# Expert stage of a decoder block: earlier turning of the last tile, and the down weights' scaling moved from GpSimd to ScalarE

### What does this kernel compute?

```python
router = xf @ gate_w.T
probs = jax.nn.softmax(router.astype(jnp.float32), axis=1).astype(x.dtype)
top_p, top_i = jax.lax.top_k(probs, TOPK)
combine = jnp.zeros((n, E), dtype=x.dtype).at[jnp.arange(n)[:, None], top_i].set(top_p)
h1 = jnp.einsum('nc,efc->enf', xf, expert_fc1)
h2 = jnp.einsum('nc,efc->enf', xf, expert_fc2)
h = jax.nn.silu(h1) * h2
out_e = jnp.einsum('enf,ecf->enc', h, expert_proj)
y = jnp.einsum('ne,enc->nc', combine, out_e)
s1 = xf @ shared_fc1.T
s2 = xf @ shared_fc2.T
shared = jax.nn.silu(s1) * s2 @ shared_proj.T
y = y + jax.nn.sigmoid(xf @ shared_gate_w.T) * shared
...
x = _layernorm(x + ffn(x), axis=-1)
```

### Which lines change?

The low part of each group of down weights was made by two operations on GpSimd, a multiplication by 64 in place and a subtraction; now ScalarE multiplies in place (`down_scale`) and GpSimd only subtracts. ScalarE's work on groups 2, 3 and 4 moves from ahead of tile 0's first activation to behind its activations 1, 2 and 3. GpSimd's softmax product of the last attention unit now stands ahead of group 0's subtraction. At the end, a group of a tile is turned as soon as the chunks that it consists of are there; tile 7's group 0 is turned and split right behind its last up projection, ahead of the last step; and tile 6's residual and normalisation (`finish`) stand behind the split of tile 7's group 1, and no longer ahead of that of group 0.

```diff
--- before.py
+++ after.py
@@ -1822,7 +1822,7 @@
         turned = [pj[0], pj[1], pj[2], vb, ptb]
 
         up_hi, up_lo = sig("up_hi", 2), sig("up_lo", 2)
-        s_dhi, s_dlo, s_wr = sem("w3_down_hi"), sem("w3_down_lo"), sem("wr_done")
+        s_dsc, s_dhi, s_dlo, s_wr = sem("w3_down_scaled"), sem("w3_down_hi"), sem("w3_down_lo"), sem("wr_done")
         s_xT, s_xh, s_xl, s_lg = sem("x3T"), sem("x3_hi"), sem("x3_lo"), sem("logits")
         s_mx, s_e, s_z, s_ze, s_gate, s_zero = (sem("soft_in"), sem("soft_exp"), sem("gate_in"), sem("gate_exp"),
                                                 sem("gates_done"), sem("zero3"))
@@ -2068,7 +2068,7 @@
                     i.then_inc(up_ready.sem, 1)
 
                 def turn3(t, g):
-                    h_done.wait(pe, t, NC3)
+                    h_done.wait(pe, t, min(NC3, -(-4 * (g + 1) * P // FC)))
                     two_before(pe, lo_done, t, g, NG3)
                     for j in range(min(4, NB3 - 4 * g)):
                         b = 4 * g + j
@@ -2115,8 +2115,10 @@
                             pe.wait_ge(s_xl, 5)
                             logits([NT - 1], ptb, D)
                         if tb is not None:
-                            if c < NG3:
+                            if c < NG3 and (t is not None or c > 0):
                                 turn3(tb, c)
+                            if c == NC3 - 1 and t is not None and t.reg is None and t.off == NT - 1:
+                                turn3(t, 0)
                             if c > 0:
                                 down(tb, c - 1)
                         if first and (t.off, c) == (1, 1):
@@ -2217,11 +2219,16 @@
                     act.wait_ge(s_xT, i + 1)
                     act.activation(x3h[:, :, x_part(i)], x_bank(i), ACT.Copy).then_inc(s_xh, 1)
 
+                def down_scale(g):
+                    act.wait_ge(ew.down_loaded, 16 * NG3)
+                    w = draw[:, 4 * g * D:min(4 * g + 4, NB3) * D]
+                    act.activation(w, w, ACT.Copy, scale=WS).then_inc(s_dsc, 1)
+
                 def down_high(g):
-                    act.wait_ge(ew.down_loaded, 16 * NG3)
+                    act.wait_ge(s_dsc, g + 1)
                     b, m = 4 * g, min(4, NB3 - 4 * g)
-                    act.activation(wdh[:, b:b + m].rearrange("p n c -> p (n c)"), draw[:, b * D:(b + m) * D], ACT.Copy,
-                                   scale=WS).then_inc(s_dhi, 1)
+                    act.activation(wdh[:, b:b + m].rearrange("p n c -> p (n c)"), draw[:, b * D:(b + m) * D],
+                                   ACT.Copy).then_inc(s_dhi, 1)
 
                 def gate_exps(i):
                     t = gate_tiles[i]
@@ -2232,16 +2239,16 @@
                 x_high(0)
                 x_high(1)
                 copy_p(LAST.before())
-                down_high(0)
                 sub_done.wait(act, LAST, 1)
                 act.activation(sc[:, LAST.parity], sc[:, LAST.parity], ACT.Exp, scale=QSCALE).then_inc(exp_done.sem, 1)
                 x_high(2)
                 x_high(3)
+                down_scale(0)
+                down_high(0)
+                down_scale(1)
+                gate_exps(0)
                 down_high(1)
-                gate_exps(0)
                 copy_p(LAST)
-                for g in range(2, NG3):
-                    down_high(g)
 
                 def silu(t, c):
                     up_ready.wait(act, t, c + 1)
@@ -2258,8 +2265,13 @@
                     for c in range(NC3):
                         if t is not None:
                             silu(t, c)
-                        if tb is not None and c < NG3:
+                        if t is not None and t.reg is None and t.off == 0 and 2 <= c + 1 < NG3:
+                            down_scale(c + 1)
+                            down_high(c + 1)
+                        if tb is not None and c < NG3 and (t is not None or c > 0):
                             high(tb, c)
+                        if t is not None and t.reg is None and (t.off, c) == (NT - 1, NC3 - 1):
+                            high(t, 0)
                         if t is not None and t.reg is None and (t.off, c) == (1, 5):
                             x_high(4)
                         if t is not None and t.reg is None and (t.off, c) == (2, 1):
@@ -2322,12 +2334,10 @@
                     b, m = 4 * g, min(4, NB3 - 4 * g)
                     pool.wait_ge(s_dhi, g + 1)
                     hi, lo = (w[:, b:b + m].rearrange("p n c -> p (n c)") for w in (wdh, wdl))
-                    w = draw[:, b * D:(b + m) * D]
-                    ch(pool.tensor_scalar(w, w, WS, None, ALU.mult))
-                    pool.tensor_tensor(lo, w, hi, ALU.subtract).then_inc(s_dlo, 1)
-
+                    pool.tensor_tensor(lo, draw[:, b * D:(b + m) * D], hi, ALU.subtract).then_inc(s_dlo, 1)
+
+                unit(LAST.before(), LAST, None, None)
                 down_low(0)
-                unit(LAST.before(), LAST, None, None)
                 pool.memset(h3[:, :, FF:], 0.0).then_inc(s_zero, 1)
                 for g in range(1, NG3 - 1):
                     down_low(g)
@@ -2567,8 +2577,12 @@
                             gate_top(1)
                         if first and (t.off, c) == (2, 3):
                             gate_out(1)
-                        if tb is not None and c < NG3:
+                        if tb is not None and c < NG3 and (t is not None or c > 0):
                             low(tb, c)
+                        if first and (t.off, c) == (NT - 1, NC3 - 1):
+                            low(t, 0)
+                        if t is None and c == 1:
+                            finish(Tile(NT - 2))
                         if first and (t.off, c) == (1, 2):
                             add_products(REST, y[:] if DONE else tile_row(Tile(NT - 1)))
                             tile_sums(Tile(NT - 1))
@@ -2576,7 +2590,7 @@
                             tile_out(Tile(NT - 1))
                     if first and t.off == 1:
                         x_low(4)
-                    if tb is not None:
+                    if tb is not None and not (first and t.off == NT - 1):
                         finish(tb)
 
                 skewed_tiles(v, front)
```

### Where does the old version spend its time?

The page is one execution under the profiler, slowest core; times in us unless marked ns, Lnnn a source line. Parts: engine busy times, 40 slices in busy tenths (PEclk is TensorE's granted clock), DMA queues, the critical chain, the costliest instruction groups (busy, mean ns, idle before and its releaser), DMA issues.

```text
span 837.7 us, 19162 instructions
## 1 busy us (share of the span) xinstructions
PE 714.3 (85%) x6950; PEld 478.1 (57%) x6950; DVE 663.0 (79%) x1275; ACT 516.0 (62%) x1531; POOL 394.3 (47%) x433
## 2 busy tenths in 40 slices
PE   3699788899597953787789999999999869999996
PEld 1255355566274742444556666666666547777775
DVE  5979789699878886599999999999999984544343
ACT  4499665666159738767668778777778532422221
POOL 1944364336545466777645555556555661000000
PEclk9999899999778985899999999999999899999999
DMA  6021101510583400333300000000003000000000
GB/s 212 9 70 20 36 11 20 99 24 12 116 269 74 131 27 0 101 102 120 139 2 1 2 0 0 0 0 0 2 2 108 2 0 2 13 8 7 6 7 13
DMA packets 59271, 36.98 MB, mean 44 GB/s; under 512 B 41184, under 2 KB 50240, under 8 KB 59200
## 3 DMA queue, kind: packets, MB, share of 16 engines
q1 hardware_dynamic: 59200, 36.03, 15.3%
HBM read 30.99 MB, written 5.03 MB: 43 GB/s over the span
## 4 chain that ended last, share of the span: by engine, by line
PE 33%; DVE 14%; ACT 6%; issue 4%; POOL 2%; DVEq 0%; ACTq 0%; POOLq 0%
PE scb L1964 3%; PE pv L1984 3%; PE ptb L2091 3%; PE vb L1939 3%; PE ptb L1991 3%; PE pjC L1939 3%; ACT qT L2164 3%; PE scb L2091 3%; PE pjB L1939 2%; ACT kT L2164 2%; PE pjA L2066 2%; PE pjC L2066 2%; PE ptb L1974 2%; PE vb L2066 2%; PE pjB L2066 2%
## 5 line engine op out<-in xcount | busy, mean ns | idle before, releaser
L2294 POOL TENSOR_TENSOR rq<-rq,mhalf 128x4 f32<-128x4 f32 x96 | 110.9, 1155 | 7.5
L1232 POOL TENSOR_TENSOR acc<-acc,far 128x488 f32<-128x488 f32 x54 | 57.9, 1074 | 90.7 <-DVE acc L1397 90.6
L1397 DVE SCALAR_TENSOR_TENSOR acc<-ring,cw,acc 128x504 f32<-128x504 f32 x108 | 79.0, 733 | 16.8 <-ACT far L1016 15.5
L2312 POOL TENSOR_TENSOR sc<-sc,rc 128x512 f32<-128x512 f32 x32 | 33.4, 1043 | 76.3 <-DVE rc L2402 76.3
L723 PE MATMUL ring<-region 128*128 128x512 f16 (+1 forms) x156 | 52.7, 352 | 19.0 <-DVE acc L1397 15.4
L1015 ACT ACTIVATE acc<-ring,cw 128x512 f32<-128x512 f32 x54 | 36.9, 684 | 44.4 <-PE ring L725 43.5
L2342 POOL TENSOR_TENSOR gs_xq<-gs_xq,spare 128x1 f32<-128x1 f32 x8 | 1.5, 191 | 125.0 <-DVE gs_xq L2549 125.0
L724 PE MATMUL ring<-region 128*128 128x512 f16 (+1 forms) x156 | 52.8, 351 | 0.0
L725 PE MATMUL ring<-region 128*128 128x512 f16 (+1 forms) x156 | 52.7, 351 | 0.0
L2164 ACT ACTIVATE qT<-pjA,prm 128x512 f32<-128x512 f32 x32 | 24.9, 778 | 38.0 <-PE pjA L1953 38.0
L1964 PEld LDWEIGHTS scb<-kT,qT 128*64 128x64 f32 x1024 | 32.5, 138 | 24.5 <-ACT kT L2164 21.1
(11 more groups left out here) (363 smaller groups left out, 2285.4 us busy)
## 6 DMA issues: line engine op xcount, KB each, us to landing
region<-in_w SPq DMA_DIRECT2D x8, 512.0 KB, 4.8
region<-in_wproj SPq DMA_DIRECT2D x8, 512.0 KB, 4.6
region<-in_wu SPq DMA_DIRECT2D x4, 704.0 KB, 6.3
gs_xq<-in_w SPq DMA_DIRECT2D x4, 640.0 KB, 4.6
kq<-in_w SPq DMA_DIRECT2D x4, 512.0 KB, 6.9
region<-in_wd SPq DMA_DIRECT2D x4, 512.0 KB, 5.6
ud_dram<-region SPq DMA_DIRECT2D x48, 32.0 KB, 1.7
Ue<-ud_dram SPq DMA_DIRECT2D x3, 512.0 KB, 3.6
```

Source lines behind the costliest of these rows:

```text
L1232: pool.tensor_tensor(a[:, :, 3:], a[:, :, 3:], f[:, :, 0:T - 3], ALU.add).then_inc(summed, 1)
L1397: i = v.scalar_tensor_tensor(dst, src, cw[:, c, 3 - tap:4 - tap], dst, ALU.mult, ALU.add)
L2294: pool.tensor_tensor(rq[:, c], rq[:, c], mhalf[:], ALU.pow).then_inc(rq_done.sem, 1)
```

### How long did it take before?

| | |
|---|---|
| time, median of 3 runs | 840.08 us (838.67 to 840.98) |
| profiled execution: time, span of the core | 839.44 us, 837.7 us |
| TensorE matmuls busy (PE) | 714.3 us, 85% |
| VectorE busy (DVE) | 663.0 us, 79% |
| ScalarE busy (ACT) | 516.0 us, 62% |
| GpSimd busy (POOL) | 394.3 us, 47% |

### Did it help?

The kernel now needs 0.52% less time.

The kernel takes 836.39 us (median of 20 runs, 829.12 to 847.95) against 840.2 us before (20 runs, 838.12 to 843.41): a ratio of 0.9948, 95% interval 0.9934 to 0.9963. The profiled execution after took 831.41 us, 5 us under its median, so its trace is not that of a usual run; a second trace of the same kernel, of an execution 4.7 us over its median, is shown with the experiments.

The account below looks back on a forecast made before the run. Only two short stretches count, where the experts begin and end, with TensorE waiting for VectorE; the loop between keeps its instructions. 2.0 + 2.0 + 0.5 = 4.5 us off 840.08 gives 835.6 us, between 833.2 and 838.4.

Parts of the forecast that it names:

- The first gating comes earlier: Start of the experts: three groups of down weights go behind activations, so ScalarE's first activation can start 2.3 us earlier; 2.0 us taken.
- What it gains at the front is kept: Start of the experts: VectorE has no pause from there until tile 0's gating is done, keeping the front's gain; 2.0 us taken.
- The end: Last step: group 0 of tile 7 turned before the last gating, its down product starting near 822.5, not 824.50; 2.0 us.
- The clock's term: Last step: tile 7's down product took 2.63 us, seemingly at the slow clock after a pause; 0.5 us back, a guess.
- tile 6's finish might hold up group 2: Last step, part of the strongest way to no gain: the finish delays group 2, leaving only about 1 us at the end.
- The way to no gain that was named: GpSimd's earlier subtractions hold up VectorE's routing, start gives nothing; tile 6's finish holds up group 2: 839.1 us, no separate chance.

### Why the number was right and its make-up was not

The main cause of the measured gain is the order of VectorE's work in the last step. Tile 6's residual and normalisation no longer stand ahead of the split of tile 7's first group, on which TensorE's down product waits. With the change's end alone the kernel took 836.8 us against 840.7 us before, which is all of the gain; with the whole change but tile 6 finished first, as before, it took 840.3 us. The change at the start of the experts gave nothing that these runs can tell from zero: alone it took 840.7 us, and its interval leaves room for a gain of 1.2 us or a loss of 2.8 us.

The forecast was 835.6 us, made of 2.0 us at the start and 2.5 us at the end. The kernel took 836.39 us, made of nothing at the start and 3.9 us at the end. That the number came out near is luck: two errors of opposite sign nearly cancel.

**The first gating comes earlier: right.** The forecast took 2.0 us for it. From the first up matmul it came after 9.28 us before and after 7.08 or 7.09 us in three of the four traces of kernels that have the change's start as it is, 2.2 us earlier. It needs both halves of the change there: with ScalarE's groups moved, but GpSimd still multiplying, it came after 8.69 us, because GpSimd held up VectorE's routing, the choice of each token's experts (a cast of 56 columns took 2.28 us, 0.19 before).

**"What it gains at the front is kept": this step failed.** The reason given was that VectorE has no pause from the first gating until tile 0's gating is done. It had none until chunk 2 was gated, but its work grew longer. Moving ScalarE's groups 2 and 3 behind activations also moved GpSimd's subtractions of them, and these now fell on VectorE's quantising of the last attention values, five 16-bit operations from and to SBUF. In a trace of the whole change two of them took 2.19 and 2.49 us where 0.43 and 0.69 us are usual, 3.56 us too long together. Before, two were held up by 1.45 us in all (1.17 and 1.14 us, 0.43 each when alone). So 2.1 of the 2.2 us were gone when chunk 2 was gated, 15.91 us after the first up matmul against 16.01 us before. Behind this, TensorE had waited 3.98 us, longer than the 1.88 us before, and its matmuls then ran at half the clock (granted clock 0.50), 1.94 and 1.97 us a group where 1.07 is usual; VectorE in turn waited 1.97 us for the activation of the last chunk. The stretch from tile 0's first up matmul to tile 1's took 23.02 us, 1.1 us longer than before. Letting GpSimd start these two subtractions only after the quantising brought the stretch to 17.81 us and the kernel to 832.9 us, against 836.5 us for the whole change on the same chip: the collision, with the pause and the slow clock behind it, is shown to take 3.6 us of time.

The Trainium skill, "SBUF — State Buffer", section "Who interferes with whom", says that GpSimd and VectorE share a pair of SBUF ports, that a VectorE instruction in a two-port mode, or one with two SBUF inputs beside a GpSimd instruction that reads SBUF, contends for it with GpSimd, and that whoever comes first keeps it for the whole instruction while the other is blocked. The trace agrees for the subtractions: the operation of 2.19 us began 0.24 us after a subtraction began and ended 0.30 us after its end. It differs for GpSimd's multiplication: in the kernel before, the operation of 1.14 us began 0.34 us after a multiplication of 2.94 us began and was done 1.46 us before its end, so it was slowed and not held to the end. The same section of the Trainium skill says that a VectorE instruction with at most one SBUF input, outside these modes, does not contend; the gating, which reads one input from PSUM, took 0.70 us beside a subtraction as without one.

**The end, mis-sized.** The down product of tile 7 was forecast to start 2.0 us earlier, and a further 0.5 us was guessed for the clock. From the start of tile 7's last up group the product began after 824.50 - 819.30 = 5.20 us before and after 2.91 us with the change, 2.3 us earlier. The clock's term was 1.6 us in these two traces: the product took 2.63 us before, at a granted clock of 0.57 and then 0.50, and 1.49 us with the change, at 1.00, and the turning behind it 1.06 and 0.60 us. Together that is 3.9 us, as measured. The clock's term is not the same in every execution. From that last up group to the last scaling of the output, three traces of kernels with the old last step took 15.83, 17.05 and 14.15 us, in the last of them at the full clock throughout; four with the new one took 11.91 to 11.94 us, all at the full clock. So the shorter wait alone is worth 2.2 us, and the rest depends on how long the clock would have been down. That tile 6's finish might hold up group 2 instead came to 0.2 us: the down product of group 2 began 0.65 us after the turning ahead of it did, that of group 1 0.44 us.

**The way to no gain that was named**, GpSimd's subtractions holding up VectorE's routing, had the right pair of engines at the wrong place: in the routing one operation of 0.22 us took 1.26 us, while before two had been held up (1.05 and 1.89 us, 0.22 and 0.17 when alone).

The first trace of the whole change, of an execution that took 831.4 us, shows what the forecast had in mind. There the clock was full at the first up matmuls (1.05 us a group), the first activation came 4.34 us after the first up matmul and not 6.48, the quantising (lines 400 to 404) fell, but for its first 0.2 us, between two subtractions (line 2337), and the start stretch took 18.67 us:

```profile
672.30 2.12 POOL L2337 TENSOR_TENSOR region<-region 128x1024 f16<-128x1024 f32 x1 [2.11 <-ACT region L2230]
...
674.23 0.47 DVE L400 TENSOR_SCALAR cat<-cat 128x1024 bf16<-128x1024 bf16 x1
...
675.66 0.69 DVE L403 TENSOR_TENSOR cat<-cat,cmag 128x1024 bf16<-128x1024 bf16 x1
...
678.09 2.13 POOL L2337 TENSOR_TENSOR region<-region 128x1024 f16<-128x1024 f32 x1 [3.66 <-ACT region L2230]
```

In the second trace of the whole change the clock was half at the first up matmuls (1.92 us a group), and the stretch took 23.02 us. Two other kernels with the same start, one with the old last step and one with tile 6 finished first, had 22.96 and 23.10 us in their traces. So three of four traces show the collision, which fits the median; how often an execution goes the one way or the other was not counted.

### What carries over to other kernels?

When work is taken off an engine or put behind something, follow its consumer too: here the gain depended on where GpSimd's operations landed beside VectorE's, and one wait that kept them apart was worth 3.6 us. In a last step, put what the longest chain waits for ahead of everything that only has to be done by the end. A single trace of a kernel with a collision that depends on timing may show the lucky execution, so compare its time with the median before reading it, and find the stretch in which it differs.

### What did the runs show of the hardware?

A GpSimd subtraction of 128x1024 held up VectorE operations that differ widely in size until it was done: 128x1024 of 16 bits (2.19 us for 0.43), 128x56 (1.26 us for 0.22) and, in the kernel before, even 128x7 (1.89 us for 0.17). Beside it the gating with an input in PSUM ran at its usual speed (0.70 us). The search for the top values took 0.57 us beside a subtraction and 0.58 us beside a multiplication; no trace has it with GpSimd idle.

The granted clock of TensorE fell after pauses in some executions and not in others. In the second trace of the whole change it fell behind the pause of 3.98 us, as the busy time in stretches of 2 us shows (length of the stretch, PE, PEld, DVE, ACT, POOL, granted clock, DMA share, GB/s):

```profile
684.00:686.00 2.00, 0.00 (x0) 0.00 (x0) 1.97 (x2) 0.05 (x1) 1.32 (x1) 1.00 0.00 0
686.00:688.00 2.00, 0.73 (x3) 0.43 (x4) 2.00 (x6) 0.00 (x0) 0.00 (x0) 0.53 0.00 0
688.00:690.00 2.00, 2.00 (x9) 0.99 (x7) 1.90 (x5) 0.00 (x0) 0.00 (x0) 0.50 0.00 0
```

The second column is PE's busy time: nothing in the first stretch, and then a whole 2 us at 0.50, the lower of the two levels. The kernel before, after a pause of 3.34 us at the first gating, went on at the full clock (1.07 us a group). The same code can go either way: in the last step of before TensorE waits 1.87 us for the first split, and then the down product took 2.63 us in the kernel before, at a granted clock of 0.57 and then 0.50, but 1.48 us, at 1.00, in the kernel that has the new order of the down weights with GpSimd still multiplying:

```profile
825.44 1.48 PE L2091 MATMUL ptb<-region 128*128 128x256 f16 x12 [1.87 <-DVE region L2539]
```
